# Attention in pairs of units, and the turned maximum row copied by VectorE

**Profiler page.** How to read it: one execution, slowest core, us unless ns; L and a number is a source line. 1 busy time by engine, 2 the same in 40 slices (tenths; PEclk the granted TensorE clock), 3 DMA queues, 4 the chain that set the end, 5 groups by cost and what they waited for, 6 DMA issues and landing times.

```text
span 210.8 us, 4549 instructions; the slowest of 8 cores (207.5 to 210.8 us)
## 1 busy us (share of the span) xinstructions
PE 194.1 (92%) x1476; PEld 149.1 (71%) x1476; DVE 132.7 (63%) x260; ACT 90.4 (43%) x133; POOL 104.5 (50%) x91
## 2 busy tenths in 40 slices
PE   5989779989999999899999999999999989999960
PEld 5967459968767997686664555556656788999940
DVE  5541997939977587767786299799923883111150
ACT  2013821531932653314395757687366053322210
POOL 7720376704650475069996769377644232222230
PEclk9999999999999999999999999999999999999995
DMA  4999994987975696319299980692000000000002
GB/s 65 306 295 324 358 336 112 233 173 213 214 236 188 135 219 164 131 22 224 58 232 307 331 325 10 222 319 111 0 3 0 3 3 0 3 0 0 3 5 103
DMA packets 8633, 31.54 MB, mean 150 GB/s; under 512 B 2080, under 2 KB 3104, under 8 KB 6816
## 3 DMA queue, kind: packets, MB, share of 16 engines
q1 hardware_dynamic: 6512, 27.80, 44.2%
q0 software_dynamic: 1024, 2.62, 5.8%
q10 hardware_dynamic: 1072, 0.80, 1.5%
HBM read 22.82 MB, written 0.52 MB: 111 GB/s over the span
## 4 chain that ended last, share of the span: by engine, by line
PE 78%; DVE 7%; issue 4%; DMA 3%; SPq 3%; ACT 2%; POOL 0%; DVEq 0%; ACTq 0%; POOLq 0%
PE S L565 9%; PE A L578 8%; PE S L721 8%; PE M L541 8%; PE M L630 5%; PE M L731 5%; PE A L594 4%; PE A L461 3%; DMA k_stack<-stage 3%; PE A L426 3%; PE A L452 3%; PE A L454 3%; PE A L453 3%; PE S L446 3%; SPq L279 3%
## 5 line engine op out<-in xcount | busy, mean ns | idle before, releaser
L965 DVE TENSOR_REDUCE half_max<-M 128x1 f32<-128x512 f32 x64 | 42.9, 688 | 18.3 <-PE M L541 17.2
L878 ACT ACTIVATE probs<-S 128x1024 f32<-128x1024 f32 x32 | 32.6, 1026 | 15.6 <-PE S L565 9.9
L1227 POOL TENSOR_TENSOR psum<-probs 128x1024 f32<-128x1024 f32 x12 | 28.6, 2382 | 15.0 <-ACT probs L878 14.6
L541 PE MATMUL M<-k_stack,q_stack 96*128 96x512 f32 x64 | 27.3, 429 | 1.3 <-DVE half_max L965 1.3
L565 PEld LDWEIGHTS S<-q_stack,k_stack 97*128 97x128 f32 x128 | 17.9, 188 | 9.2 <-issue 8.6
L565 PE MATMUL S<-q_stack,k_stack 97*128 97x256 f32 x128 | 22.5, 298 | 0.2
L1041 DVE TENSOR_SCALAR_CACHE_REDUCE ffn_w_r<-ffn_int 128x704 fp32r<-128x704 uint32 x24 | 20.1, 880 | 0.3 <-DMA ffn_int<-wd 0.3
L578 PE MATMUL A<-probs,v 128*32 128x256 f32 x256 | 19.6, 389 | 0.0
L721 PEld LDWEIGHTS S<-xs,ffn_w_r 128*128 128x128 f32 x144 | 18.3, 190 | 1.2 <-issue 0.5
L721 PE MATMUL S<-xs,ffn_w_r 128*128 128x256 f32 x144 | 18.7, 282 | 0.4 <-ACT gsil L904 0.4
L541 PEld LDWEIGHTS M<-k_stack,q_stack 96*128 96x128 f32 x64 | 12.0, 188 | 9.8 <-issue 9.4
(11 more groups left out here) (136 smaller groups left out, 389.9 us busy)
## 6 DMA issues: line engine op xcount, KB each, us to landing
wmod_sb<-wmod SPq DMA_DIRECT2D x6, 1024.0 KB, 10.8
xin<-x SPq DMA_DIRECT2D x4, 1024.0 KB, 10.2
k_stack<-stage SPq DMA_DIRECT2D x32, 128.0 KB, 4.0
ffn_int<-wg SPq DMA_DIRECT2D x1, 2816.0 KB, 14.5
ffn_int<-wu SPq DMA_DIRECT2D x1, 2816.0 KB, 21.3
ffn_int<-wd SPq DMA_DIRECT2D x1, 2816.0 KB, 13.1
k_stack<-stage POOLq DMA_DIRECT2D x16, 128.0 KB, 3.8
wp_raw<-wproj SPq DMA_DIRECT2D x1, 1024.0 KB, 7.3
```

Source lines behind the costliest of these rows:

```text
L541: pe.matmul(M[:, n % 2, :], q_stack[b][0:STACK, hg, h, qt * P:(qt + 1) * P], k_stack[b][0:STACK, hg, h, half * BANK:(half + 1) * BANK], st ...
L878: nc.scalar.activation(probs[:, u % PSLOTS, :, :].rearrange("p h t -> p (h t)"), S[:, u % 2 * 2:u % 2 * 2 + 2, :].rearrange("p h t -> p (h ...
L965: nc.vector.tensor_reduce(half_max[:, g, h, qt, half:half + 1], M[:, n % 2, :], AX.X, ALU.max).then_inc(max_done, 1)
L1227: nc.gpsimd.tensor_tensor(psum2[:, j % 2, :, :], probs[:, 2 * j % PSLOTS, :, :], probs[:, (2 * j + 1) % PSLOTS, :, :], ALU.add).then_inc(p ...
```

**Old kernel.**

| what | us |
|---|---|
| median of three runs | 210.65 |
| the profiled execution's own time | 212.42 |
| its span on the slowest core | 210.8 |
| busy in the span: PE, DVE, ACT, POOL | 194.1, 132.7, 90.4, 104.5 |
| 118 to 146 us: PE, DVE busy of 28.0 | 27.81, 23.64 |
| first scores of the units u=0, u=8, u=16, u=24 start | 104.04, 118.62, 132.52, 145.48 |
| last denominators (L594) start | 161.49 |
| DVE one maximum of 512 (L965) | 0.69 |
| DVE reciprocal, product of a half (L995, L1002) | 0.95, 0.30 |
| DVE scaling of the two rows (L1034, L1035) | 0.69 each |
| ACT copy of the turned row (L832), of one exponential (L878) | 1.01, 1.03 |

**Computes.**

```python
h = layernorm(x) * (1 + ca) + sa              # sa, ca, ga, sb, cb, gb from silu(c) @ wmod
q, k, v = heads(h @ Wqkv.T)
attn = softmax(q @ k.T / sqrt(32))            # over 1024 keys, per head
x = x + ga * ((attn @ v) @ Wproj.T + bproj)   # ga, gb kept at least 0.25 in size
h = layernorm(x) * (1 + cb) + sb
gate, up = ((h @ ((wq - 128) * s).T) for gate and up weights, 512 -> 1408)
x = x + gb * (silu(gate) * up) @ ((wq_down - 128) * s_down).T
```

**Patch.** The units are taken two at a time: two scores, then the rounds of both (at most two), then two weighted sums and the denominators. Two rounds move from the units into the projections, the remaining 14 lie at the first units of groups 0, 1 and 2. The turn stands at the fifth unit of a group instead of the seventh, and VectorE, not ScalarE, copies the row for groups 1 to 3, at the sixth unit. High and low context move one unit back. The weight pieces start at u=5 instead of u=8.

```diff
@@ -69,7 +69,7 @@
 CLOCK_STEPS = 6
 
 PIECES = 8
-PIECES_IN = {u: 1 for u in range(NKT, NKT + 2 * PIECES)} | {3 * NKT: 2, 3 * NKT + 1: 3, 3 * NKT + 2: 3}
+PIECES_IN = {u: 1 for u in range(NKT - 3, 2 * NKT + 5)} | {2 * NKT + 6: 1, 2 * NKT + 7: 1, 3 * NKT: 2, 3 * NKT + 1: 2, 3 * NKT + 2: 2}
 assert sum(PIECES_IN.values()) == 3 * PIECES
 
 
@@ -80,7 +80,7 @@
 
 ROUNDS_IN = {("V", 1, 0): 5, ("P", 1, GA): 1, ("V", 1, 1): 5, ("P", 1, GB): 1, ("K", 2, 0): 2, ("K", 2, 1): 2,
              ("Q", 2, 0): 3, ("V", 2, 0): 5, ("V", 2, 1): 5, ("S", 2, GA): 1, ("S", 2, GB): 1, ("K", 3, 0): 1,
-             ("K", 3, 1): 2, ("V", 3, 0): 6, ("P", 3, CB): 1, ("V", 3, 1): 6, ("P", 3, SB): 1}
+             ("K", 3, 1): 2, ("V", 3, 0): 6, ("P", 3, CB): 2, ("V", 3, 1): 6, ("P", 3, SB): 2}
 
 TURN_X = (("V", 0, 0), ("V", 1, 0), ("K", 2, 1))
 SECOND_SPLIT = (("V", 0, 0), ("V", 1, 0), ("Q", 2, 0))
@@ -91,12 +91,12 @@
 NORM_AT = (("K", 0, 1), ("K", 1, 0), ("V", 1, 1))
 
 FIRST_TURN = ("K", 3, 0)
-TURN_AT = NKT - 2
+TURN_AT = NKT // 2
 
 WP_HI_AT = (1, 2, 3, 4)
 WP_LO_AT = (3, 3, 4, 5)
 
-STEP_ROUNDS = (2, 2, 2, 2, 2, 2, 0, 0) + (2, 2, 0, 0, 0, 0, 0, 0)
+STEP_ROUNDS = (2, 0, 2, 0, 2, 0, 0, 0) + (2, 0, 2, 0, 0, 0, 0, 0) + (2, 0, 2, 0, 0, 0, 0, 0)
 assert sum(ROUNDS_IN.values()) + sum(STEP_ROUNDS) == NG * ROUNDS
 
 
@@ -651,34 +651,32 @@
                     turn_m(0, TURNED)
 
         pe.wait_ge(hT_hi_ready, NCH * KT)
-        for u in range(UNITS):
+        for u in range(0, UNITS, 2):
             g, kt = u // NKT, u % NKT
-            rounds = rounds_of(u)
-            if kt > 0 or g == 0:
-                scores(u)
-                for n in rounds[:1]:
-                    max_scores(n)
+            rounds = [*rounds_of(u), *rounds_of(u + 1)]
+            if kt == 0 and g > 0:
+
+                pv(u - 2)
+            scores(u)
+            scores(u + 1)
+            for n in rounds:
+                max_scores(n)
             if u == 2:
 
                 for use in USES[-2:]:
                     wait_evacuated(pe, use)
             if u >= 2:
-                pv(u - 2)
-            if kt == 0 and g > 0:
-
-                scores(u)
-                for n in rounds[:1]:
-                    max_scores(n)
-            for n in rounds[1:2]:
-                max_scores(n)
-            if u >= 4 and u % 2 == 0:
+                if kt > 0 or g == 0:
+                    pv(u - 2)
+                pv(u - 1)
+            if u >= 4 and not direct((u - 4) // 2):
                 den((u - 4) // 2)
-            for n in rounds[2:]:
-                max_scores(n)
+            if kt == 0 and g > 0 and direct(u // 2 - 1):
+                den(u // 2 - 1)
             if u in PROJ_AT:
                 proj(PROJ_AT[u])
             if kt == TURN_AT and g + 1 < NG:
-                turn_m(g + 1, rounds.start)
+                turn_m(g + 1, rounds_of(u + 1).stop)
         pv(UNITS - 2)
         den(PAIRS - 1, range(1))
         den(PAIRS - 2)
@@ -827,9 +825,9 @@
             else:
                 nc.scalar.activation(gate_raw[:, i - GA, :], bank, ACT.Copy).then_inc(bank_free[n % 2], 1)
 
-        def copy_m(g):
-            act.wait_ge(m_turned, g + 1)
-            nc.scalar.activation(q_stack[g // NHG][STACK:STACK + 1, g % NHG, :, :].rearrange("p h t -> p (h t)"),
+        def copy_first_m():
+            act.wait_ge(m_turned, 1)
+            nc.scalar.activation(q_stack[0][STACK:STACK + 1, 0, :, :].rearrange("p h t -> p (h t)"),
                                  M[0:1, :, :].rearrange("p h t -> p (h t)"), ACT.Copy).then_inc(mrow_ready, 1)
 
         def high_ctx(g):
@@ -855,7 +853,7 @@
                     if use == SECOND_SPLIT[ch]:
                         split_x(ch + 1, range(2, KT))
                 if use == FIRST_TURN:
-                    copy_m(0)
+                    copy_first_m()
                 if use == ("V", 3, 0):
                     nc.scalar.activation(spare[:, :], ones[:, 0:1], ACT.Exp)
 
@@ -882,9 +880,7 @@
                 part = WP_HI_AT.index(u)
                 act.wait_ge(wp_gated, 1)
                 nc.scalar.activation(wp_hi[:, part, :], wp_raw[:, part, :], ACT.Copy).then_inc(wp_hi_ready, 1)
-            if kt == TURN_AT and g + 1 < NG:
-                copy_m(g + 1)
-            if kt == 5 and g >= 1:
+            if kt == 6 and g >= 1:
                 high_ctx(g - 1)
         nc.scalar.activation(spare[:, :], ones[:, 0:1], ACT.Silu)
         act.wait_ge(columns_ready, 2)
@@ -987,6 +983,12 @@
                                         ALU.subtract).then_inc(hT_lo_ready, 1)
                 if kt + 2 < KT:
                     high(kt + 2)
+
+        def copy_m(g):
+            dve.wait_ge(m_turned, g + 1)
+            dve.wait_ge(mrow_ready, g)
+            nc.vector.tensor_copy(q_stack[g // NHG][STACK:STACK + 1, g % NHG, :, :].rearrange("p h t -> p (h t)"),
+                                  M[0:1, :, :].rearrange("p h t -> p (h t)")).then_inc(mrow_ready, 1)
 
         def invert(g, half):
 
@@ -1093,11 +1095,13 @@
             if kt in (3, 4) and g >= 1:
                 invert(g - 1, kt - 3)
                 scale_ctx(g - 1, kt - 3)
-            if kt == 6 and g >= 1:
+            if kt == 7 and g >= 1:
                 for half in range(OT):
                     low_ctx(g - 1, half)
             if u == 2 * NKT + 2:
                 scale_rows()
+            if kt == TURN_AT + 1 and g + 1 < NG:
+                copy_m(g + 1)
             for n in pieces_of(u):
                 convert_weights(n // PIECES, n % PIECES)
         largest_weights()
```

**After the run.** Slower: a run takes 3.8% more time than it did.

The changed kernel takes 218.92 us (median of four runs, 218.49 to 219.83) against 210.84 us for the kernel before in the same comparison: the ratio is 1.0375, with a 95% interval of 1.0316 to 1.0434. It is 8.1 us slower, where 0.7 us was forecast. The two profiled spans differ by 6.1 us (216.9 and 210.8); the profiled execution of before, 212.42 us, was longer than its median, so the traces show 6.1 of the 8.1 us.

What follows compares the result with a forecast made beforehand. VectorE's queue to the third copy was taken to bound: 118.8 us plus 28.1 us, about 147.1 us. Scores of u=24 1.6 us later, last group 1.2 us shorter, end perhaps 0.3 us more: 211.35 us, between 209.3 and 212.3.

Steps and rivals of the forecast that it cites:

- the last group: From the scores of u=24, TensorE's chain: 16.6 us before, forecast 15.4 us, giving 1.2 us back.
- VectorE's queue decides: Ahead of u=24: VectorE reaches the third row copy late, about 147.1 us, so scores start 1.6 us later than before.
- The landing of the gate weights: Before VectorE's first weight piece: transfer lands at 104.28 + 14.5 = 118.8 us, and the piece cannot start sooner.
- TensorE's price of a pair of units: Attention stage on TensorE: a full pair takes 2.57 us instead of 2.91 us, saving 0.34 us.
- What TensorE saves up to u=24: TensorE alone would reach the scores of u=24 near 144.7 us instead of 145.48 us.
- The row scaling: VectorE ahead of the third copy: row scaling, low context and final reduction counted together at 2.0 us.
- the eight maxima: VectorE between the gate weights' landing and the third copy: 8 maxima, 5.6 us in all.
- The clock: TensorE in the attention stage: taken as at full granted clock; no time put down for a fall.
- The early pieces: VectorE's weight pieces from u=5: early start buys nothing, since they await the gate weights, and everything behind waits.
- The copy itself: VectorE's turned-row copy, which the next group's scores wait for: the new dependence; two copies estimated at 1.2 us each.
- The other side: VectorE's queue drains faster than summed, copies arrive in time, TensorE keeps both savings: about 208.8 us; chance of faster 0.24.
- The end: Low context a unit later pushes the weight maximum and its transfer towards the last reciprocals: perhaps 0.3 us more.

**Why the prediction was right in direction and wrong in size.**

**The cause.** The changed kernel is 3.75% slower mainly because VectorE's two row-scaling instructions now run beside GpSimd's sums of probabilities, in a stretch in which VectorE has hardly a pause and TensorE waits for what it does last. They take 2.55 and 2.87 us instead of 0.69 us each, 4.0 us more; VectorE so comes late to the context of the group before and to the turned row of the last group, the scores of that group (u=24) wait 6.33 us for the row, and TensorE's clock then falls to half. With the row scaling moved four units earlier, where GpSimd is idle, the two took 0.69 us each, the wait fell to 1.77 us and the time to 213.28 us, a ratio to the kernel before of 1.0087 instead of 1.0375. The rest goes with the early weight pieces: with these back at their old units as well, the ratio was 0.9949. The Trainium skill, SBUF — State Buffer, section "Who interferes with whom", says that a VectorE instruction with two SBUF inputs and a GpSimd instruction that reads SBUF exclude one another, the later waiting for the earlier. The trace agrees: each scaling ended 0.54 us after the sum it met, and a weight piece, with one input, ran beside a sum at its usual 0.87 us.

**The difference in parts.** In the profiled executions, 6.1 us apart, the scores of u=24 start 5.0 us later than before (150.51 and 145.48 us; forecast 1.6 us later), the last group takes 0.7 us longer (forecast 1.2 us shorter), and what follows takes 0.4 us longer (forecast 0.3).

**VectorE's queue decides: right.** The prediction held that the third copy of the row, the one for the last group, would now stand behind VectorE's other work and come after TensorE wants it. It did. The landing of the gate weights, from which VectorE's work was counted (118.8 us; the first piece started at 118.63), the 16 pieces ahead of the third copy, the copies (estimated 1.2 us each; measured 1.22) and TensorE's price of a pair of units (2.57 us; measured 2.58) held as well. What TensorE saves up to u=24 was put too low: at 0.34 us a pair, 12 pairs give 4.1 us, but the prediction wrote 0.8 us (145.48 to 144.7). In the changed kernel TensorE was ready for the scores of u=24 at 144.18 us, though it had stood 1.37 us for the second copy; with the pieces back at their old units it was ready at 142.1 us. This lengthens the wait and not the time, which the copy sets.

**The row scaling: mis-sized.** The prediction added up VectorE's work to the third copy, 28.1 us. The sum had 2.0 us for row scaling, low context and final reduction together, taken from a trace in which GpSimd happened to have no work from 132.41 to 135.90 us while the scaling ran at 133.55 us. In the changed kernel the scaling alone took 5.3 us from start to the next instruction. This is the step that failed: it is 4.0 us more than was counted for it, and the copy ended at 150.15 us and not at 147.1 us. Against it stand the eight maxima, counted at 0.69 us each and in fact 0.60 us apart, 0.8 us less than the sum had. The scores began 0.36 us after the copy ended, for which the prediction had nothing. A duration was carried to another moment without asking what the neighbour on the other engine does there.

**The clock: left out.** The prediction expected 1.2 us back in the last group and put nothing down for what follows a wait of TensorE. From the scores of u=24 to the start of the last denominators the changed kernel takes 16.71 us, the kernel before 16.01 us. With 22 idle-filling matmuls on the identity in the wait, the granted clock stayed at 1.00, the two scores took 1.19 instead of 2.04 us, the last group took 14.70 us (1.3 us less than before, about the saving that was forecast), and the time fell to 216.98 us (ratio 1.0265), though the copy came no sooner. So about 2 us of the loss is the clock at 1.2 GHz. The Trainium skill, TensorE: Matmul & The Clock Gate, section "What's actually happening", says that a monitor of TensorE's recent activity sets the clock to half or full rate; the granted clock of 0.50 right behind the wait agrees.

**The early pieces: right that they buy nothing; they cost.** The prediction held that the early start of the weight pieces gains nothing, as they wait for the gate weights, and that all behind them waits. With the pieces back at their old units alone, the time was 216.78 us, a ratio of 1.0265 instead of 1.0375: 0.011 of the 0.0375 come from them, by way of the maxima of u=10 and of the second copy, the one for the third group: TensorE no longer waits for either. The wait at u=24 stayed at 6.32 us, since TensorE came there sooner by as much as VectorE.

**The copy itself: one of two ways.** Of the ways by which late work on VectorE can hold up TensorE, the prediction named only the copy. With the copy back on ScalarE the kernel still took 216.30 us (ratio 1.0204): TensorE then waited 4.72 us at the next unit, u=25, for exponentials that stand behind ScalarE's wait for the context.

**The other side: not refuted as a mechanism.** The prediction's way to a faster kernel was a VectorE queue that drains in time. With row scaling four units earlier and the pieces at their old units the time was 210.90 us against 212.03 us (ratio 0.9949, interval 0.9916 to 0.9983). So in the change as made the queue hid what TensorE saves on its pairs. Even then 1.78 us of wait at u=24 were left, and the 208.8 us of the prediction were not reached.

**The end: as priced, small.** Low context a unit later was to cost perhaps 0.3 us. From the start of the last denominators to the end of the span it took 49.7 us, 0.4 us more than before, in one execution of each. No run separated this.

**What to carry to other kernels.**

Before carrying an instruction's duration to a new moment, look what GpSimd does there: here VectorE instructions with two SBUF inputs were not done until 0.54 us after the GpSimd sum that they met, and 0.69 us became up to 2.87 us. When work that others wait for goes into a queue, count what stands between it and the last point where that queue itself waits; work taken out ahead of that point does not shorten the stretch behind it. In this kernel that point was the landing of the gate weights, and with three pieces fewer ahead the maxima of u=10. A wait of several us on TensorE has to be priced with the clock behind it: after 6.3 us of waiting all eight cores of the changed kernel fell to 0.50.

**What was not expected of the hardware.**

The clock can fall after a far shorter wait, and not on all cores. In the profiled execution of the kernel before, which has no such waits in its attention stage, no core's clock was below 1.00 in any stretch of 4 us ahead of 204 us. With the row scaling moved alone, seven cores waited 1.77 or 1.78 us at u=24, and the clock fell behind it on two of them, cores 4 and 6; on core 2 it had fallen behind a wait of 1.38 us at u=16. Cores 4 and 5 both waited 1.77 us at u=24. On core 5 the clock stayed whole (columns as above; the wait lies within the first two rows):

```profile
142.00:144.00 2.00, 0.90 (x20) 0.26 (x8) 1.97 (x4) 1.36 (x3) 2.00 (x2) 1.00 0.03 8
144.00:146.00 2.00, 1.33 (x12) 1.16 (x16) 1.97 (x6) 0.41 (x1) 0.41 (x1) 1.00 0.00 0
146.00:148.00 2.00, 2.00 (x34) 1.09 (x27) 2.00 (x7) 1.53 (x2) 0.27 (x1) 1.00 0.00 0
```

On core 4, with the wait again within the first two rows, it fell behind them:

```profile
144.00:146.00 2.00, 1.11 (x24) 0.39 (x12) 1.86 (x5) 1.36 (x4) 2.00 (x3) 1.00 0.04 8
146.00:148.00 2.00, 1.12 (x9) 1.02 (x9) 1.97 (x6) 0.20 (x1) 0.62 (x1) 1.00 0.00 0
148.00:150.00 2.00, 2.00 (x25) 1.13 (x28) 2.00 (x5) 1.74 (x2) 0.05 (x1) 0.59 0.00 0
150.00:152.00 2.00, 2.00 (x18) 0.91 (x9) 2.00 (x7) 0.00 (x0) 2.00 (x1) 0.55 0.00 0
```

Cores 4, 6 and 2 were the three slowest of that execution (211.6, 210.7 and 210.4 us; 207.9 us for core 5). Not all of that is the clock here: core 4 was already 2.2 us behind core 5 at the scores of u=24 (146.88 and 144.67 us). A kernel's time is that of its slowest core, so a wait that costs most cores nothing but itself can still cost the kernel a stretch at 1.2 GHz. What makes the one core fall and not the other was not tried.
